# Tokens of an attention and LoRA layer divided over eight cores: interleaved with one program, or contiguous with four programs

## The diff under test

Each core of a batch gets a contiguous run of tiles: 11, 8, 7 and 6 tiles that end at tile 11, 19, 26 and 32. A core loads x, and computes keys and values, only up to its last tile. Each query tile goes over the key tiles up to its own, two a step (one in the last step where their number is odd), and only its last key tile is masked. The program is built four times and a register read from memory chooses one on every engine. ScalarE copies a tile's attention sum out of PSUM (`copy_av`), and `av` of the tile after next waits for that copy; the reciprocal is in four instructions of 128 columns, two in each of two steps, and the product reads the copy. `rows` is issued up to one step later than before. The core with 11 tiles goes through the output projection twice, with 6 and with 5 tiles, and loads all weight pieces both times. All the attention's outputs are loaded back after the attention; before, those of three of the eight heads were loaded during the last head.

```diff
+ROLES = ((11, 11), (19, 8), (26, 7), (32, 6))
...
+    def __init__(self, no):
+        self.no = no
+        self.E, self.N = ROLES[no]
+        self.S0 = self.E - self.N
+        E, N = self.E, self.N
...
+        nch = (N + 3) // 4
+        self.chunks = []
+        for c in range(nch):
+            t0 = sum(n for _, n in self.chunks)
+            self.chunks.append((t0, (N - t0 + nch - c - 1) // (nch - c)))
+        self.C = nch
+
+        self.steps = []
+        self.first, self.last = [], []
+        for i in range(N):
+            v = self.S0 + i + 1
+            self.first.append(len(self.steps))
+            for p in range(0, v, 2):
+                self.steps.append((i, list(range(p, min(p + 2, v))), p // 2, p + 2 >= v))
+            self.last.append(len(self.steps) - 1)
+        self.ST = len(self.steps)
+        self.NS = KVH * self.ST
+
+        self.quads = []
+        for r, (i, kts, k, end) in enumerate(self.steps):
+            if k % 2 == 1:
+                self.quads.append((r - 1, r))
+            elif end:
+                self.quads.append((r,))
+        self.QH = len(self.quads)
+        self.quad_at = {q[-1]: n for n, q in enumerate(self.quads)}
+        self.tile_quads = [sum(1 for q in self.quads if self.steps[q[0]][0] <= i) for i in range(N)]
+
+        self.RW = 5 if no == 0 else 6
...
+        self.rounds = [(0, 6), (6, 11)] if no == 0 else [(0, N)]
+        self.outs = [(z, oc, t) for z, (a, b) in enumerate(self.rounds) for oc in range(8) for t in range(a, b)]
...
+            def scores(s):
+                h, r = s // ST, s % ST
+                i, kts, k, end = R.steps[r]
...
+                for k, kt in enumerate(kts):
+                    mm = t.matmul(p_sc[s % 2][:, k, :], kbuf[z][:, kt * 128:(kt + 1) * 128], qbuf[z][:, i, :, :],
+                                  start=True, stop=True)
+                mm.then_inc(s_sc, 1)
...
+            def av(s):
+                h, r = s // ST, s % ST
+                i, kts, k, end = R.steps[r]
+                tile = N * h + i
+                if end:
+                    t.wait_ge(s_mask, R.masks_upto(s))
+                else:
+                    t.wait_ge(s_exp, s + 1)
+                if k == 0 and tile >= 2:
+                    t.wait_ge(s_avc, tile - 1)
+                for n, kt in enumerate(kts):
+                    mm = t.matmul(p_av[tile % 2], vbuf[h % 2][:, kt, :], pbuf[:, s % 4, n, :],
+                                  start=(kt == 0), stop=(end and n == len(kts) - 1))
+                mm.then_inc(s_av, 1)
+
+            def rows(h, n):
+                qd = R.QH * h + n
+                r = R.quads[n][-1]
+                i, kts, k, end = R.steps[r]
+                tile = N * h + i
+                t.wait_ge(s_quad, qd + 1)
+                if k < 2 and tile >= 1:
+                    t.wait_ge(s_rcp, tile)
+                t.matmul(p_rs, onesb[:], pq[qd % 2][:], start=(k < 2), stop=end).then_inc(s_rw, 1)
...
+            t.wait_ge(s_qev, J)
+            scores(0)
+            for s in range(NS + 2):
+                if s + 1 < NS:
+                    scores(s + 1)
+                if s < NS:
+                    fillers(s)
+                if 1 <= s <= NS:
+                    av(s - 1)
+                if s >= 2 and (s - 2) % ST in R.quad_at:
+                    rows((s - 2) // ST, R.quad_at[(s - 2) % ST])
...
+            for z, (ta, tb) in enumerate(R.rounds):
+                for oc in range(8):
+                    for pc in range(8):
+                        t.wait_ge(w_ld[w % 4], 16 * (w // 4 + 1))
+                        for tile in range(ta, tb):
+                            pos = tile - ta
+                            if pc == 0:
+                                if oc > 0:
+                                    t.wait_ge(s_oev, out_no[(z, oc - 1, tile)] + 1)
+                                elif z > 0:
...
+                                dc = 8 * pc + k
+                                if pc < 4:
+                                    lhs = xn[:, dc, tile * 128:(tile + 1) * 128]
+                                else:
+                                    hd = dc - 32
+                                    if oc == 0 and pos == 0 and hd % 4 == 0:
+                                        t.wait_ge(at_ld[hd // 4], 16 * (z + 1))
+                                    lhs = attnT[:, hd // 4, pos, hd % 4, :]
+                                mm = t.matmul(obank[pos], lhs, wr[R.pslot[w % 4]][:, k, :], start=(dc == 0), stop=False)
+                            if tile == tb - 1:
+                                mm.then_inc(s_wfree, 1)
+                            if pc == 7:
+                                if z == 0 and oc == 0 and pos == 0:
...
+            def mask(s):
+
+                i, kts, k, end = R.steps[s % ST]
+                v.wait_ge(s_exp, s + 1)
+                pb = pbuf[:, s % 4, len(kts) - 1, :].rearrange("p (a m) -> p a m", a=4)
+                v.tensor_tensor(pb, pb, tri[:].unsqueeze(1).to_broadcast([128, 4, 128]), ALU.mult).then_inc(s_mask, 1)
...
+            def reciprocal(tile, half):
+                if half == 0:
+                    v.wait_ge(s_rcp, tile + 1)
+                x = rinv[tile % 2]
+                for k in (2 * half, 2 * half + 1):
+                    v.reciprocal(x[:, k * 128:(k + 1) * 128], x[:, k * 128:(k + 1) * 128]).then_inc(s_rinv, 1)
+
+            def normalise_attn(tile):
+                v.wait_ge(s_avc, tile + 1)
+                v.wait_ge(s_rinv, 4 * (tile + 1))
+                if tile >= 2:
+                    v.wait_ge(a_st[tile % 2], 16 * (tile // 2))
+                v.tensor_tensor(aout[tile % 2][:], avs[tile % 2][:], rinv[tile % 2][:], ALU.mult).then_inc(s_norm, 1)
+
+            for s in range(NS + 6):
+                if s < NS and R.steps[s % ST][3]:
+                    mask(s)
+                for tile in range(TK):
+                    if s == R.last_step(tile) + 4:
+                        reciprocal(tile, 0)
+                    if s == R.last_step(tile) + 5:
+                        reciprocal(tile, 1)
+                        normalise_attn(tile)
...
+            def copy_av(tile):
+                a.wait_ge(s_av, R.last_step(tile) + 1)
+                if tile >= 2:
+                    a.wait_ge(s_norm, tile - 1)
+                a.copy(avs[tile % 2][:], p_av[tile % 2]).then_inc(s_avc, 1)
+
+            def copy_rows(tile):
+                a.wait_ge(s_rw, R.quad_done(tile))
+                if tile >= 2:
+                    a.wait_ge(s_norm, tile - 1)
+                a.copy(rinv[tile % 2][:], p_rs).then_inc(s_rcp, 1)
...
+            def load_at(z, k):
+                a, b = R.rounds[z]
+                n = N * (k + 1)
+                for y in range(2):
+                    s.wait_ge(a_st[y], 16 * ((n + 1 - y) // 2))
+                s.dma_start(out=attnT[:, k, 0:b - a, :, :],
+                            in_=sc_a[k, :, a:b, :].rearrange("p i (a m) -> p i a m", a=4)).then_inc(at_ld[k], 16)
+
...
+            def out_count(n):
+
+                return sum((b - a) * min(8, max(0, n - 8 * z)) for z, (a, b) in enumerate(R.rounds))
+
+            nblk = 8 * len(R.rounds)
+
+            def load_bias(n):
...
+                if tile == R.rounds[z][1] - 1:
+                    if 8 * z + oc + 2 < nblk:
+                        load_bias(8 * z + oc + 2)
+                    if oc == 7 and z + 1 < len(R.rounds):
...
-        def av(s):
-            h, r = s // STEPS, s % STEPS
-            i, p, dg = STEP[r]
-            tile = NT * h + i
-            if dg >= 0:
-                t.wait_ge(s_mask, masks_upto(s))
-            else:
-                t.wait_ge(s_exp, s + 1)
-            if p == 0 and tile >= 2:
-                t.wait_ge(s_norm, tile - 1)
-            for k in range(2):
-                kt = 2 * p + k
-                mm = t.matmul(p_av[tile % 2], vbuf[h % 2][:, kt, :], pbuf[:, s % 4, k, :],
-                              start=(p == 0 and k == 0), stop=(p == 2 * i + 1 and k == 1))
-            mm.then_inc(s_av, 1)
-
-        def rows(qd):
-            s = 2 * qd
-            h, r = s // STEPS, s % STEPS
-            i, p, _ = STEP[r]
-            tile = NT * h + i
-            t.wait_ge(s_quad, qd + 1)
-            if p == 0 and tile >= 1:
-                t.wait_ge(s_rcp, tile)
-            t.matmul(p_rs, onesb[:], pq[qd % 2][:], start=(p == 0), stop=(p == 2 * i)).then_inc(s_rw, 1)
...
-        def normalise_attn(tile):
-            ls = last_step(tile)
-            v.wait_ge(s_rcp, tile + 1)
-            v.wait_ge(s_av, ls + 1)
-            v.reciprocal(rinv[tile % 2][:], rinv[tile % 2][:]).then_inc(s_rinv, 1)
-            v.wait_ge(s_rinv, tile + 1)
-            if tile >= 2:
-                v.wait_ge(a_st[tile % 2], 16 * (tile // 2))
-            v.tensor_tensor(aout[tile % 2][:], p_av[tile % 2], rinv[tile % 2][:], ALU.mult).then_inc(s_norm, 1)
...
+    programs = [role_programs(Role(n)) for n in range(len(ROLES))]
...
```

(190 more changed lines are left out.)

1372 lines of the change are left out of this document (677 added, 695 removed).

## What the kernel has to compute

```python
# x: [2, 4096, 4096]; 32 query heads, 8 key/value heads of 128; 16 LoRAs of rank 32 (gate picks them), one shared
xn = _layernorm(x)
qkv = jnp.einsum('bsd,od->bso', xn, w_qkv)                      # q 4096, k 1024, v 1024 columns
q, k = _apply_rope(q, cos, sin), _apply_rope(k, cos, sin)
scores = jnp.einsum('bhqd,bhkd->bhqk', q, k) * scale
scores = jnp.where(causal, scores, jnp.finfo(scores.dtype).min) # causal: lower triangle over 4096 tokens
attn = softmax(scores); out = jnp.einsum('bhqk,bhkd->bhqd', attn, v)
attn_out = jnp.einsum('bso,do->bsd', out, w_o)
# a group of 1024 tokens of a batch has one row of gate
delta = B_eff (A_eff xn) + lora_B_shared (lora_A_shared xn)
return x + attn_out + (xn @ kernel + bias + delta)
```

## The kernel as it stood

| | before |
|---|---|
| time, median of 3 runs | 3041.28 us (3038.08 to 3162.23) |
| profiled execution | 3040.37 us, span 3038.8 us, slowest of 8 cores (3035.5 to 3038.8) |
| granted TensorE clock, mean of each core | 0.985 to 0.987 |
| busy PE / DVE / ACT / POOL | 2884.9 / 1181.6 / 749.2 / 111.4 us |
| queue of POOL (weights, x) | 171.59 MB, 35.0% of 16 engines' span |
| queue of SP and others | 153.45 MB, 17.9% of 16 engines' span |

### One profiled run, no edit

One profiled execution on the slowest core, in us unless ns is written; L12 is line 12 of the kernel. 1 busy time (PEld: TensorE's weight loads), 2 busy tenths in 40 slices (PEclk: granted clock), 3 DMA queues, 4 the chain that ended last, 5 costly groups with the idle time before them and its releaser, 6 DMA issues.

```text
span 3038.8 us, 37640 instructions; the slowest of 8 cores (3035.5 to 3038.8 us)
## 1 busy us (share of the span) xinstructions
PE 2884.9 (95%) x13232; PEld 1294.1 (43%) x13232; DVE 1181.6 (39%) x1589; ACT 749.2 (25%) x823; POOL 111.4 (4%) x210
## 2 busy tenths in 40 slices
PE   5689999999999999999999998988999999999999
PEld 2234444444444443434443443444444444444444
DVE  1144424424425176676657576675110011011011
ACT  2010000000000165656565565667000000000000
POOL 2000000000000000000000000000000000000000
PEclk8889999999999999999999999999999999999999
DMA  9984754754848824132322314165665564665562
GB/s 156 184 165 138 160 107 129 173 105 118 181 77 141 159 51 96 30 84 46 72 54 60 72 49 94 31 97 101 159 131 88 121 139 91 117 135 105 106 125 63
DMA packets 179894, 327.43 MB, mean 108 GB/s; under 512 B 87872, under 2 KB 104768, under 8 KB 160192
## 3 DMA queue, kind: packets, MB, share of 16 engines
q0 software_dynamic: 37408, 171.59, 35.0%
q1 hardware_dynamic: 142304, 153.45, 17.9%
HBM read 446.22 MB, written 41.94 MB: 161 GB/s over the span
## 4 chain that ended last, share of the span: by engine, by line
PE 80%; DVE 10%; DMA 3%; issue 3%; another core or an unknown queue 2%; ACT 1%; DVEq 0%; SPq 0%; ACTq 0%
PE pt L681 29%; PE pt L507 14%; PE pt L500 13%; PE pt L525 11%; PE pt L550 6%; PE pt L627 5%; DVE rinv L867 4%; DMA xt<-xtok 3%; DVE prs L856 2%; PE pt L639 2%; ACT pb L992 1%; DVE pq L860 1%; DVE pb L847 1%; PE pt L690 0%
## 5 line engine op out<-in xcount | busy, mean ns | idle before, releaser
L992 ACT ACTIVATE pb<-pt 128x1024 bf16<-128x1024 f32 x576 | 584.6, 1024 | 355.7 <-PE pt L550 348.6
L525 PE MATMUL pt<-xn,wqb 128*128 128x512 bf16 x2048 | 518.8, 381 | 0.0
L507 PE MATMUL pt<-wv,xr 128*128 128x512 bf16 x2048 | 450.3, 382 | 39.5 <-ACT eo L929 33.6
L681 PE MATMUL pt<-wr,attnT 128*128 128x512 bf16 x2048 | 452.5, 379 | 0.0
L500 PE MATMUL pt<-xr,wk 128*128 128x512 bf16 x2048 | 443.8, 379 | 0.0
L681 PE MATMUL pt<-wr,xn 128*128 128x512 bf16 x2048 | 443.3, 379 | 0.0
L627 PE MATMUL pt<-pb,vb 128*128 128x512 bf16 x1152 | 346.5, 383 | 26.5 <-DVE aout L871 18.1
L895 DVE TENSOR_TENSOR res<-pt,res 128x512 f32<-128x512 f32 x64 | 44.3, 692 | 799.5 <-PE pt L690 799.5
L550 PE MATMUL pt<-qb,kb 128*128 128x512 bf16 x1152 | 347.0, 383 | 1.8 <-ACT eo L955 1.2
L507 PEld LDWEIGHTS pt<-wv,xr 128*128 128x128 bf16 x2048 | 201.2, 98 | 288.6 <-issue 52.3
L525 PEld LDWEIGHTS pt<-xn,wqb 128*128 128x128 bf16 x2048 | 201.3, 98 | 244.9 <-issue 5.6
(11 more groups left out here) (86 smaller groups left out, 901.3 us busy)
## 6 DMA issues: line engine op xcount, KB each, us to landing
xt<-xtok SPq DMA_DIRECT2D x224, 256.0 KB, 4.3
xr<-xg POOLq DMA_DIRECT2D x64, 512.0 KB, 12.9
wqb<-wq POOLq DMA_DIRECT2D x32, 1024.0 KB, 8.2
wr<-kern POOLq DMA_DIRECT2D x32, 1024.0 KB, 10.1
wr<-wo POOLq DMA_DIRECT2D x32, 1024.0 KB, 9.5
res<-xres SPq DMA_DIRECT2D x64, 256.0 KB, 6.8
out<-res SPq DMA_DIRECT2D x64, 256.0 KB, 6.3
wk<-wk POOLq DMA_DIRECT2D x8, 1024.0 KB, 54.0
```

Source lines behind the costliest of these rows:

```text
L507: mm = t.matmul(bank[:, half, :], x[:, dc % 4, tile * 128:(tile + 1) * 128], wv[:, dc, half * CH:(half + 1) * CH], start=(dc == 0), stop=( ...
L525: mm = t.matmul(bank, wqb[slot][:, dc, :], xn[:, dc, half * CH:(half + 1) * CH], start=(dc == 0), stop=(dc == 31))
L681: mm = t.matmul(obank[tile], lhs, wr[(w + 2) % 4][:, k, :], start=(dc == 0), stop=False)
L992: a.activation(pbuf[:, s % 4, :, :], p_sc[s % 2][:], AF.Exp, scale=SCALE, bias=-SHIFT).then_inc(s_exp, 1)
```

## Measured

New time over old: 0.9124, so faster.

The changed kernel took 2771.9 and 2774.7 us. Runs in which the cores of a whole die showed a lower granted clock (for this kernel three, of 3052 to 3165 us, with 0.83 to 0.89 on the slower die) are left out of every comparison here. The ratio to the time before is 0.9124, 95% interval 0.9098 to 0.9151: 8.8% faster. The forecast was 2810 us, 2755 to 2885.

What follows compares the result with a forecast made beforehand. TensorE was taken to bound every stage, so time follows the fullest core's matmul count. From 3041 us, 205 for matmuls and 45 for attention waits were subtracted and 20 added for ScalarE, giving about 2810 us, range 2755 to 2885.

Steps and rivals of the forecast that it cites:

- 205 us net of the longer attention: Whole kernel: the fullest core's count of 512-column matmuls falls by 944, at 0.217 us each 205 us, attention's 608 more included.
- an addition of 45 us: Attention: idle time of `rows` waiting for quads (49 us) and `av` (26 us) should mostly go, returning some 45 us.
- charged 20 for the last head: Attention, against the gain: 48 more ScalarE copies, and 90 rather than 72 exponential steps in the last head, some 20 us.
- forecast 0.7: Transfers: a weight piece serves 6 tiles, not 8; the DMA share rises from 0.55 to about 0.7, still hidden.
- strongest way to the other side: Core with 11 tiles: loads pace it at both ends; 2423 us of matmuls and about 650 of waits give 3070 us.
- two stages at half speed: Core with 11 tiles: its 5-tile round and short key/value stage run at half speed, paced by loads.

## Looking back

### Why the prediction was right, and where it was 37 us off

**The main cause.** TensorE's matmuls on the fullest core set the time. The count of 512-column matmuls on that core fell from 12,896 to 11,952; the output stage of the slowest core went from 902.8 to 677.8 us, 225 us for 1040 matmuls of 0.217 us, and the first head's queries by another 14. The prediction named this as 205 us net of the longer attention. The ends of the other cores bear out the count: the core with 7 tiles has 272 matmuls less than the one with 6, 59 us at 0.217, and ended 66 us earlier; the one with 8 has 1056 less, 229 us, and ended 238 us earlier. With the tokens divided into 10, 8, 8 and 6 tiles, which is less work in sum, the core that went from 7 to 8 tiles ended at 2984 to 2987 us and the kernel took 2989.

**More than half of the gain hangs on the tile's end.** The prediction took the new tile's end (late `rows`, divided reciprocal, copy out of PSUM) as an addition of 45 us to the count's 205. The new division with the old tile's end took 2935 us, a ratio of 0.9645 or 108 us less than before, where the prediction's terms without the 45 would give 185; the new tile's end in the old division took 3001 us, 43 us less; both together 266. So the two do not add, and the forecast came near because it was made for both at once. The likely reason is the length of a step (two key tiles against a query tile); no run changed that alone. Before, a step of the attention in the first seven heads had 4.5 matmuls of its own and 3.56 of the next head's queries, 8.06 x 0.217 = 1.75 us. On the core with 6 tiles it has 4.44, and 256 query matmuls of 384 columns (41.8 us in the first head, 0.163 each) over 90 steps: 1.43 us. Between two quads (the sums of two steps' probabilities) at an old tile's end VectorE had a 3.35 us reciprocal, a 0.69 us product and the next quad of 1.1 us, at times a rotation of queries too: 5.1 us, longer than two steps by 1.6 us before (3.5 us) and by 2.2 us now (2.9 us). The row sums' matmul (`rows`) waited 49 us for quads before, 132 us in the new division with the old tile's end, 4.7 us at the longest, and 21 us with the new one. Of the 155 us between the last two, 110 are idle time of TensorE in the attention and 44 longer busy time, at a mean granted clock of 0.96 against 1.00. `rows` put one step earlier alone made 60 of them, the undivided reciprocal alone 18, both at a clock of 1.00, and the copy out of PSUM nothing (2770.5 us without it on the cores with 8, 7 and 6 tiles); the rest appears when all are undone together, and was not taken apart.

**The step that failed is the size of the attention's waits.** Of 75 us of recorded idle time the prediction returned 45, without saying how the 45 come about, and it charged 20 for the last head: 25 us returned in sum. By the count, the attention's matmuls fill 979 us before (4512 x 0.217) and 1008 us after (3232 x 0.217, 1856 of 384 columns x 0.163, and 3.5 for small LoRA matmuls); it took 1080.5 and 1037.6. So 101 us lay beyond the matmuls before and 30 after: 71 were returned, not 25. Two things were missed.

- The idle time recorded ahead of `rows` and `av` (the matmul by the values), 49 + 26 us, was not all that the waits cost. Behind some of the waits matmuls ran at half rate, and these count as busy. Before, the granted clock was below full in nine of 54 windows of 20 us in the attention, 0.91 in four of them that lie at heads' starts, where tiles of 2 and 4 steps follow each other, and 0.76 in one at the start of the last head; after, it was 1.00 in all 52. The deficits, each times its 20 us, add to 16 us of full clock. TensorE's busy time fell by 226 us where the count gave 205, or 211 with the LoRA products, which the prediction left out and which also shrank with the tiles. The Trainium skill ("Trainium Kernel Development and Optimization", section Performance Expectations) warns that matmul busy time is a bad metric for how close a kernel is to roofline, because matmuls are pipelined. This trace shows another reason: the busy time of before held matmuls at half rate. Two of the nine windows (us; busy time of TensorE, its weight loads, VectorE, ScalarE and GpSimd; granted clock; DMA share; GB/s):

```profile
1195.00:1215.00 20.00, 15.94 (x67) 6.58 (x66) 17.74 (x18) 9.37 (x11) 0.00 (x0) 0.91 0.48 132
2015.00:2035.00 20.00, 14.74 (x85) 7.53 (x84) 17.42 (x18) 9.99 (x13) 1.03 (x2) 0.76 1.05 118
```

- The last head did not become longer; the prediction had it grow by 18 more steps of exponentials. From the last query matmul to the first output matmul it is 126.8 us against 131.1, with 90 steps rather than 72. ScalarE is busy for 102.8 of these 126.8 us and does not bound it; TensorE is busy for 116.6. Before, TensorE was idle there for 21.5 us, now for 10.2, and the clock was 0.95; the new tile's end alone, in the old division, brought the stretch to 124.9 us. Before and after (columns as above):

```profile
2004.90:2136.00 131.10, 109.60 (x559) 51.39 (x558) 87.51 (x112) 90.89 (x112) 8.14 (x11) 0.95 0.60 99
1965.70:2092.50 126.80, 116.56 (x635) 50.38 (x634) 79.72 (x134) 102.81 (x121) 5.93 (x9) 1.00 0.41 71
```

Against these 46 us stand 13 that the start lost: the first wait for constants took 35.2 us on this core, 16.8 before. With the 6 us by which the LoRA products shrank, they make 39, near the 37.

**Transfers were judged rightly.** In the output stage the share of the DMA engines rose from 0.57 to 0.69 (forecast 0.7), and TensorE waited for no weights there. The prediction's strongest way to the other side was that loads pace the core with 11 tiles, with 650 us of waits beside its 2423 us of matmuls; the 650 were not worked out from its two stages at half speed, which by the count would add 870. That core lost 29.7 us in one wait for a query weight, took 197 us beyond its 2423, and ended at 2620 us, 150 us ahead of the slowest.

### What to carry to other kernels

Where one engine is busy throughout, divide by that engine's instructions on the fullest core, stage by stage, rather than by equal numbers of tiles; programs that differ by core may pay for it. When work is taken out of the steps that hide another engine's burst, check that the burst still fits in the shorter step: here the same tile's end cost 155 us in the new division and 43 in the old. Look at the granted clock as well as at idle time before sizing what a wait costs.

### What the runs showed of the hardware

- In the new division with the old tile's end, matmuls of 512 columns started every 0.43 us instead of 0.217 after a wait of 4.71 us, the lower of the clock's two levels (1.2 and 2.4 GHz); the granted clock over 1434 to 1444 us, the end of that wait included, was 0.67. The Trainium skill ("TensorE: Matmul & The Clock Gate", Part 1) says that idling drops the array to half its clock until it has been busy again; the trace agrees. The kernel before shows the same after a wait of 2.68 us at a head's start, where the next four matmuls started 0.40 to 0.43 us apart.
- With TensorE at work on all eight cores the mean granted clock of each was 0.985 to 0.987 in the profiled execution before and 0.978 to 0.993 in the one after.
- A reciprocal of 128x512 took 3.35 us, one of 128x128 0.90 us at the median and two in a row 1.76 us. The four parts so take some 0.2 us more than the whole, and yet the kernel with the whole one took 18 us more.
- A matmul of 384 columns took 0.163 us from start to start against 0.217 for 512: 0.75 of the time for 0.75 of the columns.
